# Attention of layers 0 and 2: the values as stationary operand in column groups, the transposed probabilities as moving operand, and the copies of the probabilities ahead in the order of two engines

### What does this kernel compute?

```python
# layer 0
q, k, v = heads of 8 from query @ Wq.T, key @ Wk.T, value @ Wv.T
attn = (q @ k.T + skew(q @ Er.T)) / sqrt(8)
attn = softmax(where(causal, attn, -inf))
out  = attn @ v                            # per head, then 16 heads side by side
x    = x + tanh(g) * out
# layer 2
scores = where(mask + future != 0, -1e9, q @ k.T / sqrt(8))
out    = (softmax(scores) @ v) @ WO
```

### What does the change do?

The product with the values swaps its operands: the stationary operand is now a slice of 32 columns of the values instead of the 128 columns of transposed probabilities, and the moving one is the 128 columns of transposed probabilities instead of 96 columns of values. The result stands as heads by queries, so a group ends with a copy of the 128x512 bank by ScalarE and four transposes by TensorE before VectorE divides. In ScalarE's and VectorE's order the copy of unit i-2 now stands ahead of the exponentials or minima of unit i. In layer 2 the copies alternate between ScalarE and VectorE; in layers 0 and 1 they stay on VectorE. VectorE's end of a group comes two rounds later in its order.

```diff
-COPIER = ["V"] * (2 * N8 + N1) + ["AV"[i % 2] for i in range(N3)]
+COPIER = ["V"] * (N8 + N1) + ["AV"[i % 2] for i in range(N8)] + ["AV"[i % 2] for i in range(N3)]
...
 # ScalarE
+            def copy_heads(layer, k):
+
+                m = NT * (layer // 2) + k
+                act.wait_ge(pv_done, BASE[layer] + LAST[layer][k] + 1)
+                act.wait_ge(heads_turned, m)
+                nc.scalar.activation(sg[:, 0, :], OB[(GROUPS[layer] + k) % 2], ACT.Copy).then_inc(heads_copied, 1)
...
             def attention(layer):
-                for i in range(len(UNITS[layer]) + WEIGH + 2):
+                for i in range(len(UNITS[layer]) + WEIGH + 3):
...
+                    if 0 <= i - TURN < len(UNITS[layer]):
+                        copy_probs(layer, i - TURN)
                     if i < len(UNITS[layer]):
                         exps(layer, i)
-                    if 0 <= i - TURN < len(UNITS[layer]):
-                        copy_probs(layer, i - TURN)
+                    if layer != 1 and i - WEIGH in LAST[layer]:
+                        copy_heads(layer, LAST[layer].index(i - WEIGH))
...
 # VectorE, finish
-                dve.wait_ge(pv_done, u + 1)
                 if layer in (0, 2):
-                    O = OB[g % 2][:, 0:NH * (DH + 1)].rearrange("p (h e) -> p h e", h=NH)
+                    dve.wait_ge(heads_turned, NT * (layer // 2) + k + 1)
+                    O = OB[g % 2].rearrange("p (h e) -> p h e", h=NH)
...
             def attention(layer):
                 n = len(UNITS[layer])
-                for i in range(n + WEIGH + 2):
+                for i in range(n + WEIGH + 3):
                     if layer == 0:
                         other_values(i)
+                    if 0 <= i - TURN < n:
+                        copy_probs(layer, i - TURN)
                     if i < n:
                         minima(layer, i)
-                    if 0 <= i - TURN < n:
-                        copy_probs(layer, i - TURN)
-                    if i - WEIGH in LAST[layer]:
-                        finish(layer, LAST[layer].index(i - WEIGH))
+                    done = i - WEIGH - (0 if layer == 1 else 2)
+                    if done in LAST[layer]:
+                        finish(layer, LAST[layer].index(done))
...
 # TensorE, weigh
-                        hh, jt, last = (h + k, 0, 0) if g == 4 else (h + k // 2, k % 2, 1)
-                        a = (DH + 1) * (NH * (t - t % 2 + jt) + hh)
-                        ins = nc.tensor.matmul(OB[grp % 2][:, 9 * hh:9 * hh + WIDE], pt, v9[:, a:a + WIDE],
-                                               start=(jt == 0), stop=(jt == last))
+                        n, jt, last = (k, 0, 0) if g == 4 else (k % 2, k // 2, 1)
+                        hh, c = h + n, P * ((h + n) // 4)
+                        a, row = (DH + 1) * (NH * (t - t % 2 + jt) + hh), 32 * (hh % 4)
+                        at = P * n if g == 4 else P * (2 * n + jt)
+                        ins = nc.tensor.matmul(OB[grp % 2][row:row + 32, c:c + P], v9[:, a:a + 32],
+                                               PT[:, u % 2, at:at + P], start=(jt == 0), stop=(jt == last))
...
+            def turn_heads(layer, k):
+
+                m, bank = NT * (layer // 2) + k, OB[(GROUPS[layer] + k) % 2]
+                pe.wait_ge(heads_copied, m + 1)
+                for c in range(4):
+                    ins = nc.tensor.transpose(bank[:, P * c:P * c + P], sg[:, 0, P * c:P * c + P], ident[:])
+                ins.then_inc(heads_turned, 1)
+
             def attention(layer):
                 n = len(UNITS[layer])
-                for i in range(n + WEIGH + 2):
+                for i in range(n + WEIGH + 3):
...
                     if 0 <= i - WEIGH < n:
                         weigh(layer, i - WEIGH)
+                    if layer != 1 and i - WEIGH - 1 in LAST[layer]:
+                        turn_heads(layer, LAST[layer].index(i - WEIGH - 1))
```

More of the change, by code:

```diff
@@ L351, in build @@
         swapped = [sem(f"swapped{c}") for c in range(4)]
+        heads_copied, heads_turned = sem("heads_copied"), sem("heads_turned")
         heads_ready, pair_hi, pair_lo = sem("heads_ready"), sem("pair_hi"), sem("pair_lo")
@@ L1192, in finish @@
                 elif layer == 1:
+                    dve.wait_ge(pv_done, u + 1)
                     O = OB[g % 2][:, 0:2 * (D + 1)].rearrange("p (t e) -> p t e", t=2)
```

### Where does the old version spend its time?

One profiled execution on the slowest core, in us unless ns is written; L12 is line 12 of the kernel. 1 busy time (PEld: TensorE's weight loads), 2 busy tenths in 40 slices (PEclk: granted clock), 3 DMA queues, 4 the chain that ended last, 5 costly groups with the idle time before them and its releaser, 6 DMA issues.

```text
span 754.3 us, 13869 instructions
## 1 busy us (share of the span) xinstructions
PE 689.9 (91%) x4642; PEld 549.7 (73%) x4642; DVE 528.5 (70%) x1560; ACT 415.9 (55%) x905; POOL 200.6 (27%) x230
## 2 busy tenths in 40 slices
PE   7878999999999999989889999898999999999984
PEld 5567989887777787777779998676753467676763
DVE  7354778867899976478589998548857456666553
ACT  3455868367666664333135655387635476566640
POOL 3213222342344531110210000127723423222301
PEclk9597999989999999999999999989999999999997
DMA  4897998573422000000060001015222000000000
GB/s 133 262 303 221 278 308 276 166 196 110 164 89 87 3 0 29 1 1 1 1 195 2 1 2 62 31 34 179 83 60 53 0 2 1 1 10 1 9 2 14
DMA packets 45409, 63.60 MB, mean 84 GB/s; under 512 B 6146, under 2 KB 26714, under 8 KB 44186
## 3 DMA queue, kind: packets, MB, share of 16 engines
q1 hardware_dynamic: 45338, 62.72, 27.4%
HBM read 44.28 MB, written 16.32 MB: 80 GB/s over the span
## 4 chain that ended last, share of the span: by engine, by line
PE 56%; DVE 18%; DMA 8%; issue 7%; ACT 7%; SPq 2%; POOL 2%; DVEq 0%; POOLq 0%; ACTq 0%
PE ps L1783 7%; PE ps L1934 7%; PE ps L1935 6%; PE ps L1936 6%; DMA relpos<-arenaB 5%; PE ps L1764 5%; PE ps L1816 3%; PE ps L1684 3%; PE ps L1830 2%; DVE PT L1166 2%; DVE Sx L1154 2%; DVE hl L1442 2%; DMA arenaB<-relpos 1%; PE ps L1749 1%; DVE smin L1224 1%
## 5 line engine op out<-in xcount | busy, mean ns | idle before, releaser
L769 ACT ACTIVATE PR<-Sx,smin 128x256 f32<-128x256 f32 (+1 forms) x264 | 102.2, 447 | 59.0 <-DVE smin L1154 57.8
L1783 PE MATMUL ps<-v,PT 128*128 128x96 f32 x768 | 105.9, 284 | 6.0 <-DVE PT L1166 6.0
L1783 PEld LDWEIGHTS ps<-v,PT 128*128 128x128 f32 x768 | 99.1, 202 | 9.5 <-DVE PT L1166 9.1
L1764 PE MATMUL ps<-in_front,PR 128*128 128x128 f32 x656 | 99.1, 283 | 3.7 <-ACT PR L769 2.9
L1764 PEld LDWEIGHTS ps<-in_front,PR 128*128 128x128 f32 x656 | 75.8, 145 | 17.8 <-issue 11.3
L645 POOL TENSOR_TENSOR wl<-ring,wh 128x256 fp32r<-128x256 f32 x64 | 57.4, 902 | 78.9 <-ACT wh L881 78.9
L1684 PEld LDWEIGHTS ps<-ones 128*128 128x128 f32 x568 | 70.2, 201 | 3.4 <-issue 1.8
L1684 PE MATMUL ps<-ones 128*128 128x128 f32 x568 | 71.4, 284 | 1.0 <-POOL ones L593 1.0
L1224 DVE TENSOR_REDUCE smin<-ps 128x1 f32<-128x512 f32 x64 | 41.2, 685 | 43.2 <-PE ps L1816 43.1
L796 ACT ACTIVATE PR<-ps,smin 128x512 f32<-128x512 f32 x64 | 43.4, 683 | 48.9 <-DVE smin L1224 39.9
L1166 DVE COPY PT<-ps 128x512 f32<-128x512 f32 x100 | 68.7, 687 | 2.3 <-PE ps L1764 1.9
(11 more groups left out here) (316 smaller groups left out, 1397.6 us busy)
## 6 DMA issues: line engine op xcount, KB each, us to landing
relpos<-arenaB SPq DMA_DIRECT2D x48, 256.0 KB, 4.5
arenaB<-relpos SPq DMA_DIRECT2D x48, 256.0 KB, 4.5
arenaA<-cwd SPq DMA_DIRECT2D x16, 512.0 KB, 5.4
ring<-in_f_dram SPq DMA_DIRECT2D x24, 256.0 KB, 4.0
arenaA<-qpd SPq DMA_DIRECT2D x24, 192.0 KB
arenaA<-kpd SPq DMA_DIRECT2D x24, 192.0 KB
ring<-in_g_dram SPq DMA_DIRECT2D x16, 128.0 KB, 2.8
qpd<-ring SPq DMA_DIRECT2D x8, 192.0 KB, 2.9
```

Source lines behind the costliest of these rows:

```text
L769: ins = nc.scalar.activation(PR[:, u % 2, k * w:(k + 1) * w], Sx[:, u % 2, k * w:(k + 1) * w], ACT.Exp, bias=smin[:, u % 2, k:k + 1], scal ...
L1764: ins = nc.tensor.transpose(TP[u % 2][:, P * k:P * k + P], PR[:, u % 2, P * k:P * k + P], ident[:])
L1783: ins = nc.tensor.matmul(OB[grp % 2][:, 9 * hh:9 * hh + WIDE], pt, v9[:, a:a + WIDE], start=(jt == 0), stop=(jt == last))
```

### What were the times without the change?

| | |
|---|---|
| time, median of 3 runs | 757.82 us (752.92 to 759.09) |
| profiled execution, its own time | 757.12 us |
| its span, granted TensorE clock | 754.3 us, 0.957 |
| PE / PEld / DVE / ACT busy | 689.9 / 549.7 / 528.5 / 415.9 us |
| products with the values (L1783), both layers | PE 105.9 us, PEld 99.1 us |
| copies of the probabilities (L1166) | DVE 68.7 us, 687 ns each |
| transposes (L1764, all layers) | PE 99.1 us |

### Did it help?

Run time went up by 1.5%.

The changed kernel takes 767.22 us (median of 4 runs, 765.75 to 769.19) against 756.83 us of the kernel before in the same series: a ratio of 1.0148, with a 95% interval of 1.0118 to 1.0178. The profiled execution took 767.76 us. The forecast was 767 us.

What follows compares the result with a forecast made beforehand. Layer 2 was taken as paced by TensorE, layer 0 by the round trip of the relative scores to about 95 us. Terms of 4, 4, 0 and 1 summed to +9 us: 767 us predicted, range 746 to 787.

Steps and rivals of the forecast that it cites:

- The loop: Layer 2: transposes, copy, minima and exponentials over two rounds, 3.01 us plus 0.1 for hops: 1.56 us per unit against 1.53.
- units of four heads: Layer 2: with four minima and four exponentials per unit, estimated 0.2 us worse per unit.
- The saving in the products: TensorE: a unit's eight value-product records fall from 1.03 to about 0.51 us, TensorE's share of a unit to about 1.0.
- the loop in layer 2: Layer 2: 32 x 0.03 plus 16 x 0.2 us for the longer pace per unit, adding 4 us.
- the group ends there: Layer 2: TensorE waits for ScalarE's copy, then turns the heads (0.60); about 1 us new each, adding 4 us.
- layer 0: Layer 0 after 95 us: 0.1 to 0.2 us gained on some 25 units, as much lost at group ends, net 0.
- the clock: TensorE: idle gaps may lower the granted clock, adding 1 us.

### Why was the prediction right, and where it was not?

**The main cause: two costs of about equal size, the place of the copies in the order and the turning of the heads, stood against a gain that pays for only one of them.** The kernel took 767.22 us, 10.4 more than before. Four kernels with the new products show it. They differ in the place of VectorE's copies in layers 0 and 1 (ahead of the next minima, as in the change, or behind them, as before) and in whether the heads are copied and turned at the end of a group:

| | heads turned | turning left out |
|---|---|---|
| copies ahead | 767.22 us (the change) | 755.66 us |
| copies behind in layers 0 and 1 | 757.89 us | 748.75 us |

- The gain: with neither cost, the shorter products and the alternating copies of layer 2 (still ahead of its minima) bring 7.2 us (748.75 against 755.98 for the kernel before in that series, with a 95% interval of 2.5 to 12.9).
- The order costs 9.3 us with the turning and 6.9 without it.
- The turning at 16 group ends costs 9.1 us with the copies behind and 11.6 with them ahead.

With one of the two costs gone, the kernel comes out level with the one before (0.9983 and 1.0019 of its time). The order can cost as much without the new products: the old kernel with nothing but the new order in all three attentions took 768.46 us, 1.0149 times its time. There VectorE does every copy, and 5.5 us of the loss lie in layer 2, 3.0 in layer 0.

**The loop was right.** The prediction said that a copy ahead of the minima ties transposes, copy, minima and exponentials into a loop over two rounds, 3.01 us and hops, 1.56 us per unit (a unit is a piece of work of four or two heads), and 0.2 worse with units of four heads. In layer 2 of the change VectorE's copies are 3.06 us apart outside the group ends, 1.53 per unit, with just these steps between them, and 3.59 with units of four heads, 0.26 per unit more. The old pace there was 1.53, so the loop adds some 4.2 us over 16 such units (an estimate), where 4 were forecast. The saving in the products was a little smaller than forecast, 0.52 us per unit: PE's busy time fell by 46.8 us over 96 units, 0.49 each, and at a granted clock of 1.00 a unit's product went from 1.03 to 0.63 us, 0.40 less.

**The total was right by luck: errors that cancel.** The forecast added 9 us: 4 for the loop in layer 2, 4 for the group ends there, 0 for layer 0 and 1 for the clock. Two terms failed, layer 0 and the group ends.

Layer 0 was put at nothing, since shorter steady units would pay for the group ends. The steady units did get shorter, from 1.75 to 1.55 us. But layer 0 took 112.6 us from first to last scores, against 107.0 before and 104.0 with the copies put back behind, and 2.0 us more until its last division. The gain was lost in the disturbed rounds (group ends, the projections for other layers). These are the scores of the last unit of a group and of the next unit, first with the copies ahead, then with them behind:

```profile
104.80 0.39 PE L1761 MATMUL ps<-arenaA 72*128 72x128 bf16 x4
108.21 0.38 PE L1761 MATMUL ps<-arenaA 72*128 72x256 bf16 x2
```

```profile
101.09 0.39 PE L1765 MATMUL ps<-arenaA 72*128 72x128 bf16 x4
103.45 0.38 PE L1765 MATMUL ps<-arenaA 72*128 72x256 bf16 x2
```

That round took 3.41 us with the copies ahead and 2.36 with them behind. The reading is that a copy ahead makes VectorE stand still for a late transpose, 1.77 us at one group's end, while scores for its next minima lie ready, and that a copy behind lets it go on. Short rounds of 1.11 us after some ends take back a part, not all. The prediction priced the loop by its steady length and left out the slack that it takes away. How much each kind of round costs was not measured by itself.

In layer 2 the loop was put at 4 us and the group ends at 4. Layer 2 grew by 2.2 us in all. The turning costs 5.8 us there, more than the 4 forecast (81.2 us with it, 75.4 without). What was not counted is a gain: in the old kernel VectorE's division at a group's end stood in the way of the next minima, and two rounds of every twelve were long:

```profile
412.61 0.25 DVE L1175 RECIPROCAL rsum<-ps 128x16 f32<-128x16 f32 x1
413.80 0.38 PE L1749 MATMUL ps<-arenaA 72*128 72x256 bf16 x2
416.36 0.38 PE L1749 MATMUL ps<-arenaA 72*128 72x256 bf16 x2
```

One took 2.56 us and the other 2.28, where the rest took 1.53: by estimate 7 us over the layer. The change does the division two rounds later, and without the turning layer 2 took 75.4 us, 3.6 less than before, though the loop was in it. No run moved the division alone.

The granted clock, put at 1 us, is not separated from the rest. In layer 0's two stretches it was 0.72 and 0.96 in the change and 0.79 and 1.00 with the copies put back behind, so it changed together with the order. In the old kernel the new order costs its time with next to no change of clock: 0.85 and 1.00 against 0.82 and 1.00 in layer 0, and 0.96 against 0.98 in layer 2, where the larger part of that loss lies.

Left open: 1.9 us of the profiled execution's 11.3 lie ahead of layer 0's first scores, where the code is the same. The old kernel with the new order also began them at 32.7 us, and the kernels with the copies behind at 31.5 to 32.9, against 30.8 before, so this part differs from one execution to the next and need not belong to the change.

### What carries over to other kernels?

In a pipeline over engines that work through their orders one after the other, count rounds: putting "consume unit i-2" ahead of "produce unit i" on one engine makes the distance between the two the length of a loop. Add up the steps of that loop, divide by its rounds, and ask not only whether the result exceeds the pace of the slowest engine but how much is left to take up a late round. The same order can be bad in one layer and good in another: with every copy behind, layer 0 fell by 10.1 us, while layer 2, where ScalarE does half of the copies, grew by 2.1. And a product whose result lies the other way round pays for its way back: here turning it took 9 to 12 us, more than the 7 that the products and the alternating copies had saved. When two costs are each as large as the loss, leaving out one of them does not show the main cause; leave out both, and each alone.

### What did the runs show of the hardware that had not been expected?

Busy time of TensorE and its weight loads was no guide to the time. (The Trainium skill, "Perfetto Trace Analysis", section "Identifying the Most-Contended Engine", names the busy share of weight loads, beside the rate of useful arithmetic, as the measure of how near TensorE is to its limit, and calls the share of matmuls a poor one.) Neither share tells of the loss here: in the old kernel with the new order alone the load share went from 73% to 72% and the matmul share stayed at 91%, while the time rose by 11.8 us. In the change the load share fell to 65%, mainly since the loads became shorter.

A stationary operand of 32 columns made the product of a unit 0.63 us at a granted clock of 1.00, against 1.03 with 128 columns, although the moving operand grew from 96 to 128 columns. The eight weight loads of that unit took 0.36 us, and before the change 0.97 of the 1.03:

```profile
423.77 0.97 PEld L1783 LDWEIGHTS ps<-v,PT 128*128 128x128 f32 x8
```

So at 128 columns the loads followed each other almost without a gap, which points to them as what had set the pace of the products.
